# A graph kernel: routing with four or three buffers and no lag, and one comparison for eight tiles in the first walk

## The diff under test

For `conv2` and `msg` the routing has four and three buffers of `tile_hot`, `lane_far`, `lane_hi` and `lane_lo` in place of two, and PE multiplies a column in the same step in which DVE makes it (lag 0 in place of 3). In `conv1` routing keeps two buffers and its lag of 4. There DVE makes `hot` for eight tiles with one tensor_tensor, comparing the records with an f32 iota that lies in a PSUM bank (`iota_far`), in place of eight tensor_scalar on a bf16 iota in SBUF; the comparison for the ranks reads the same numbers in PSUM. In both `conv` walks DVE loads 16 block numbers at a time in place of 8.

```diff
-ROUTED = {"conv1": (2, 0, True), "conv2": (8, 2 * (T - 1), False), "msg": (6, 2 * (T - 1) + 8 * T, False)}
-ROUTE_LAG = {"conv1": 4, "conv2": 3, "msg": 3}
+ROUTED = {"conv1": (2, 0, True, 2), "conv2": (8, 2 * (T - 1), False, 4), "msg": (6, 2 * (T - 1) + 8 * T, False, 3)}
+ROUTE_LAG = {"conv1": 4, "conv2": 0, "msg": 0}
...
-    lane_far, lane_hi, lane_lo = (space[k] for k in ("lane_far", "lane_hi", "lane_lo"))
     prefix = bank[2][:, 0:NB]
+    iota_far = bank[3][:, 0:P]
...
-            per_turn, first_column, late = ROUTED[name]
+            per_turn, first_column, late, slots = ROUTED[name]
             route_at, route_lag = ROUTE_AT[name], ROUTE_LAG[name]
...
+            if routes:
+                tile_hots = [tile_hot[:, k, :] for k in range(2)]
+                tile_hots += [sb(f"{name}_tile_hot{k}", [P, KT], F16, scope)[:, :] for k in range(2, slots)]
+                lane_far = sb(f"{name}_lane_far", [P, slots, P], F32, scope)
+                lane_hi = sb(f"{name}_lane_hi", [P, slots, P], F16, scope)
...
 
+            def hots(t, c):
+
+                return t * 2 + c // HU + 1 if ranks else t * U + c + 1
+
             def route_column(t, c, k):
 
                 return (t + c // U - late) * per_turn + k
+
+            def slot_free(t, c, k):
+
+                n = route_column(t, c, k)
+                return n - k if late and k < slots else n - slots + 1
 
...
             def block_of(eng, regs, t, c):
 
-                if c % HU == 0:
-                    eng.load(regs, block_row[0:1, bass.ds(t * U + c, HU)])
-                return eng.snap(regs[c % HU], min_val=0, max_val=NB - 1)
+                if c % len(regs) == 0:
+                    eng.load(regs, block_row[0:1, bass.ds(t * U + c, len(regs))])
+                return eng.snap(regs[c % len(regs)], min_val=0, max_val=NB - 1)
...
-                                sp.wait_ge(hot_set.handle, hot_set.at(t * U + (h + 1) * HU - U))
+                                sp.wait_ge(hot_set.handle, hot_set.at(hots(t - 1, h * HU + HU - 1)))
                                 sp.sem_inc(waits_passed.handle, 1)
...
-                                ins = pe.matmul(bank[RB + q][:, 0:size], lane[:, k % 2, :], tile_hot[:, k % 2, a:a + size], start=False, stop=True,
+                                ins = pe.matmul(bank[RB + q][:, 0:size], lane[:, k % slots, :], tile_hots[k % slots][:, a:a + size], start=False, stop=True,
                                                 skip_group_check=True)
                             if half == 1:
                                 ins.then_inc(routed.handle, 1)
...
-                            pe.wait_ge(hot_set.handle, hot_set.at(t * U + c + 1))
+                            pe.wait_ge(hot_set.handle, hot_set.at(hots(t, c)))
...
-                    regs = [dve.alloc_register(f"{name}_dve_block{j}") for j in range(HU)]
+                    regs = [dve.alloc_register(f"{name}_dve_block{j}") for j in range(U if kind == "conv" else HU)]
                     if ranks:
                         dve.memset(got[:, :, width:], 1.0)
                         dve.memset(tile_hot[:, :, :], 0.0)
+                        dve.tensor_copy(iota_far, iota[:, :])
...
-                                              iota_h[:, 0:NB].unsqueeze(1).to_broadcast([P, RC, NB]), ALU.is_equal).then_inc(rank_hot_set.handle, 1)
+                                              iota_far[:, 0:NB].unsqueeze(1).to_broadcast([P, RC, NB]), ALU.is_equal).then_inc(rank_hot_set.handle, 1)
 
                     def read_place(t, c, first):
...
                                 n = route_column(t, c, k)
                                 if ranks and k == 0:
                                     dve.wait_ge(place_split.handle, place_split.at(t * 2))
-                                if late or not first or k >= 2:
-                                    if not (late and k < 2):
-                                        dve.wait_ge(routed.handle, routed.at(n - 1))
-                                    else:
-                                        dve.wait_ge(routed.handle, routed.at(route_column(t, c, 0)))
-                                dve.tensor_scalar(tile_hot[:, k % 2, :], space["tiles_h"][:, :], tile_of[:, bass.ds(first_column + n, 1)], None,
+                                if late or not first or k >= slots:
+                                    dve.wait_ge(routed.handle, routed.at(slot_free(t, c, k)))
+                                dve.tensor_scalar(tile_hots[k % slots], space["tiles_h"][:, :], tile_of[:, bass.ds(first_column + n, 1)], None,
                                                   ALU.is_equal).then_inc(tile_hot_set.handle, 1)
 
...
+                        if ranks:
+                            if s % HU == 0:
+                                here = record[s // HU][:, :, 1:2].bitcast(F32).to_broadcast([P, HU, P])
+                                dve.tensor_tensor(hot[:, s:s + HU, :], here, iota_far.unsqueeze(1).to_broadcast([P, HU, P]),
+                                                  ALU.is_equal).then_inc(hot_set.handle, 1)
+                            return
                         if kind == "msg":
                             ins = dve.tensor_scalar(hot[:, s, :], iota[:, :], word(s, 1), word(s, 2), ALU.is_equal, ALU.mult)
                         else:
...
-                                    act.activation(lane_far[:, k % 2, :], space["lane_mid"][:, :], ACT.Abs,
+                                    act.activation(lane_far[:, k % slots, :], space["lane_mid"][:, :], ACT.Abs,
                                                    bias=lane_of[:, column]).then_inc(lane_far_set.handle, 1)
-                                    if late or not first or k >= 2:
-                                        act.wait_ge(routed.handle, routed.at(n - 1 if not (late and k < 2) else route_column(t, c, 0)))
+                                    if late or not first or k >= slots:
+                                        act.wait_ge(routed.handle, routed.at(slot_free(t, c, k)))
                                         act.sem_inc(waits_passed.handle, 1)
                                     act.wait_ge(lane_far_set.handle, lane_far_set.at(n + 1))
-                                    act.activation(lane_hi[:, k % 2, :], lane_far[:, k % 2, :], ACT.Relu, bias=code_hi[:, column],
+                                    act.activation(lane_hi[:, k % slots, :], lane_far[:, k % slots, :], ACT.Relu, bias=code_hi[:, column],
                                                    scale=-float(P << LOWBITS)).then_inc(lanes_set.handle, 1)
-                                    act.activation(lane_lo[:, k % 2, :], lane_far[:, k % 2, :], ACT.Relu, bias=code_lo[:, column],
+                                    act.activation(lane_lo[:, k % slots, :], lane_far[:, k % slots, :], ACT.Relu, bias=code_lo[:, column],
                                                    scale=-float(P)).then_inc(lanes_set.handle, 1)
 
...
-        hot_set.phase_over(KT)
+        hot_set.phase_over(2 * T if ranks else KT)
```

More of the change, by code:

```diff
@@ L238, in edge_space @@
     take("tail", "tile_hot", KT, F16)
-    take("tail", "lane_far", 2 * P)
-    take("tail", "lane_hi", P, F16)
-    take("tail", "lane_lo", P, F16)
     take("tail", "hot_hi", RC * NB, BF16)
@@ L255, in edge_space @@
     space["hot_hi"] = space["hot_hi"].rearrange("p (g c b) -> p g c b", g=2, c=RC)
-    for name in ("lane_far", "lane_hi", "lane_lo"):
-        space[name] = space[name].rearrange("p (s l) -> p s l", s=2)
     return space
@@ L1098, in walk @@
                 leaky = sb(f"{name}_leaky", [P, 2, 4, HEADS], F32, scope)
+            if routes:
[3 more added lines that the diff above has]
+                lane_hi = sb(f"{name}_lane_hi", [P, slots, P], F16, scope)
+                lane_lo = sb(f"{name}_lane_lo", [P, slots, P], F16, scope)
             acc = {"conv": sums_conv, "msg": sums_msg, "cos": sums_cos, "gat": sums_gat}[kind]
             list_v = records[key].rearrange("(p c) w -> p c w", c=KT)
+            def hots(t, c):
+                return t * 2 + c // HU + 1 if ranks else t * U + c + 1
             def route_column(t, c, k):
                 return (t + c // U - late) * per_turn + k
+            def slot_free(t, c, k):
+                n = route_column(t, c, k)
+                return n - k if late and k < slots else n - slots + 1
             def route_steps(t, c, first):
@@ L1271, in _ @@
                         dve.memset(tile_hot[:, :, :], 0.0)
+                        dve.tensor_copy(iota_far, iota[:, :])
                         dve.memset(lane_hi[:, :, :], 0.0).then_inc(ones_set.handle, 1)
+                        dve.wait_ge(ones_set.handle, ones_set.at(1))
                     dve.wait_ge(blocks_in.handle, blocks_in.at(16))
```

## What the kernel has to compute

```python
def _graph_conv(h, s, d, W, b, norm_src, norm_dst):        # twice in the first layer
    h = h * norm_src
    m = jax.ops.segment_sum(h[s], d, num_segments=N)
    m = m * norm_dst
    return m @ W + b
...
msgs = edge_weight[:, None] * h[edge_src]                                   # second layer
agg = jax.ops.segment_sum(msgs, edge_dst, num_segments=N_NODES)
...
out = jax.ops.segment_sum(h_src * attn[:, None], tgt, num_segments=num_nodes)   # third layer, tgt is src
...
msg = alpha[:, :, None] * feat[src]                                         # fourth layer
rst = jax.ops.segment_sum(msg, dst, num_segments=N_NODES)
```

## Where the time went without the edit

| | |
|---|---|
| median of three runs | 13925.76 us |
| lowest to highest | 13908.6 to 13926.77 us |
| profiled execution | 13910.05 us |
| its span | 13907.9 us |
| mean granted TensorE clock | 0.864 |
| PE, DVE, ACT, POOL busy (share of the span) | 70%, 63%, 31%, 62% |

### One profiled run, no edit

One profiled execution on the slowest core, in us unless ns is written; L12 is line 12 of the kernel. 1 busy time (PEld: TensorE's weight loads), 2 busy tenths in 40 slices (PEclk: granted clock), 3 DMA queues, 4 the chain that ended last, 5 costly groups with the idle time before them and its releaser, 6 DMA issues. The chain is left out here.

```text
span 13907.9 us, 287709 instructions
## 1 busy us (share of the span) xinstructions
PE 9797.8 (70%) x54289; PEld 6373.7 (46%) x54290; DVE 8762.4 (63%) x35577; ACT 4355.2 (31%) x15647; POOL 8589.9 (62%) x8833
## 2 busy tenths in 40 slices
PE   4556666666666666667777773677777578888887
PEld 4433333343333333344444442555555356666666
DVE  5566666664444444465555556777777667777777
ACT  0011001023333333332222221333333246666653
POOL 0067777755666666627777771677777447777750
PEclk9766666669999999979999995889989668888889
DMA  0132222222222222212222221222222334444430
GB/s 21 52 83 77 76 76 77 76 76 68 64 64 64 64 64 64 64 37 53 53 53 53 53 53 29 51 54 54 54 54 54 38 89 107 108 107 108 108 83 18
DMA packets 622431, 903.90 MB, mean 65 GB/s; under 512 B 309405, under 2 KB 448957, under 8 KB 622132
## 3 DMA queue, kind: packets, MB, share of 16 engines
q0 software_dynamic: 367040, 816.32, 23.5%
q1 hardware_dynamic: 255348, 87.11, 2.5%
HBM read 845.50 MB, written 59.83 MB: 65 GB/s over the span
## 5 line engine op out<-in xcount | busy, mean ns | idle before, releaser
L1169 POOL DMA_INDIRECT conv_got<-rows_conv,conv_record x3520 | 3459.4, 983 | 1814.4 <-issue 994.3
L1371 DVE TENSOR_TENSOR sums<-sums,bank 128x128 f32 (+3 forms) x8800 | 2769.2, 315 | 1413.2 <-PE bank L1256 1131.5
L1209 PE MATMUL bank<-sums 128*128 128x512 f16 x14064 | 3375.4, 363 | 0.0
L1310 DVE TENSOR_SCALAR sums<-sums 128x1760 f16<-128x1760 f16 x1758 | 1200.4, 683 | 2216.4 <-PE bank L1209 2211.7
L1256 PE MATMUL bank<-conv_got,conv_hot 128*128 128x128 bf16 (+1 forms) x10560 | 1341.4, 244 | 1601.8 <-DVE conv_hot L1321 1143.8
L1169 POOL DMA_INDIRECT cos_got<-rows_cos,cos_record x1760 | 1667.0, 947 | 813.7 <-issue 499.9
L1169 POOL DMA_INDIRECT msg_got<-rows_msg,msg_record x1760 | 1723.9, 979 | 683.9 <-issue 524.1
L1169 POOL DMA_INDIRECT gat_got<-rows_gat,gat_record x1760 | 1677.3, 953 | 543.1 <-issue 428.9
L1256 PEld LDWEIGHTS bank<-conv_got,conv_hot 128*128 128x128 bf16 x10560 | 801.9, 105 | 2328.1 <-DVE conv_hot L1321 1397.3
L1397 ACT ACTIVATE sums<-sums 128x128 f16<-128x128 f32 x1758 | 706.3, 402 | 3535.4 <-PE bank L1209 3507.0
L1209 PEld LDWEIGHTS bank<-sums 128*128 128x128 f16 x14064 | 1275.9, 101 | 953.5 <-issue 118.5
(11 more groups left out here) (330 smaller groups left out, 15392.0 us busy)
## 6 DMA issues: line engine op xcount, KB each, us to landing
conv_got<-rows_conv,conv_record POOLq DMA_INDIRECT x3520
msg_got<-rows_msg,msg_record POOLq DMA_INDIRECT x1760
cos_got<-rows_cos,cos_record POOLq DMA_INDIRECT x1760
gat_got<-rows_gat,gat_record POOLq DMA_INDIRECT x1760
rows_gat<-gat_rows_rows SPq DMA_DIRECT2D x98, 130.0 KB, 2.1
rows_conv<-first_part SPq DMA_DIRECT2D x14, 672.0 KB, 4.4
conv_record<-records_dst SPq DMA_DIRECT2D x440, 16.0 KB
rows_cos<-cos_rows_rows SPq DMA_DIRECT2D x98, 65.0 KB, 1.9
```

The costliest lines, as they stand in the source:

```text
L1169: pool.indirect_dma_start(out=got[:, s, 0:width], out_offset=None, in_=rows, in_offset=bass.IndirectOffsetOnAxis(ap=record[s // HU][:, s % ...
L1209: ins = pe.matmul(bank[RB + q][:, 0:size], lane[:, k % 2, :], tile_hot[:, k % 2, a:a + size], start=False, stop=True, skip_group_check=True)
L1310: dve.tensor_scalar(tile_hot[:, k % 2, :], space["tiles_h"][:, :], tile_of[:, bass.ds(first_column + n, 1)], None, ALU.is_equal).then_inc( ...
L1371: dve.tensor_tensor(row, row, bank[banks[s % len(banks)]][:, 0:row.shape[-1]].unsqueeze(1), ALU.add).then_inc(added.handle, 1)
```

## A guess before measuring

With the second walk's lockstep of DVE and PE gone, GpSimd's gathers and their issue were to bound the walks. 13926 us less 507 (second walk) and 50 (first) gave about 13370 us, range 13200 to 13490.

## Measured

Change in run time: -2.5%.

The changed kernel takes 13577.84 us (median of four runs, 13546.79 to 13582.29), against 13925.15 us for the kernel before beside it: a ratio of 0.9748, 95% interval 0.9732 to 0.9765. That is 347 us off. Two of the three routed walks became shorter, and the third became longer.

A forecast was written before the change was run, and what follows sets the result against it.

The forecast's parts named there:

- both waits should go: Second walk: four buffers and no lag remove DVE's 1016 us wait for a tile_hot buffer and PE's 731 us for conv_hot.
- GpSimd's gathers bound what is left: Second walk without the waits: the densest engine bounds it; GpSimd is 0.96 us a tile busy, plus 0.27 us of issue.
- the floor of 1.28 us a tile: Second walk: falls from 1.568 to 1.28 us a tile, the third walk's pace of gather plus issue, 507 us off.
- the third walk stays: Third walk: already at its floor of 1.283 us a tile, so its time is unchanged, though DVE's 543 us wait shrinks.
- way to the other side: First and third walks: denser DVE work slows gathers by a quarter, 1144 us lost against 557 gained, near 14510 us.
- GpSimd gains where DVE reads less from SBUF: First walk: gathers run faster beside fewer SBUF-fed DVE operations, put at 0.03 us a tile, some 50 us.

## Review

### Why the prediction was right in direction and wrong in size

The forecast was 13370 us, with a range of 13200 to 13490; the kernel took 13577.84 us, against 13925.15 us before. The time fell by 347 us because the second of the three walks with routing (a walk passes over all 1760 tiles) fell from 2749 to 2365 us, by 384 us. There two buffers together with a lag of three steps had made DVE wait for PE in the step in which PE waited for DVE, 1016 and 731 us in a window of 2100 us, and GpSimd behind them 434 us for records. The change removed these waits. With two buffers and no lag the second walk took 2282 us, with four buffers and the old lag 2357 us: either part alone would have done it. That step of the prediction, "both waits should go", was right, and so was the next, that GpSimd's gathers bound what is left.

- **The step that failed is the floor of 1.28 us a tile, and with it "the third walk stays".** The forecast took the third walk's 0.98 us a gather and 0.30 us of issue as a floor that the change would leave alone, and put the second walk on it. Issue stayed at 0.30 us, but the mean gather grew to 1.04 us in both walks. The second walk came to 1.344 us a tile, 384 us off instead of 507. The third went from 1.284 to 1.336 us, 92 us lost where the forecast was none. The first gained 68 us, where 50 were put in. 384 + 68 - 92 = 360 us is nearly the 363 us between the two profiled spans; 507 + 50 = 557 us had been forecast.
- **Why the floor was wrong.** The third walk's 0.98 us a gather was taken for GpSimd's own. It was 0.945 us, the median in every walk before and after (within 2 ns), plus stretches that tile_hot caused, DVE's comparison of 1760 elements for a routed column. Undisturbed, a gather and its issue take 0.945 + 0.305 = 1.25 us. What comes on top depends on when tile_hot starts: 0.1 to 0.2 us ahead of a gather it costs it 0.40 us, 0.2 to 0.3 us into the gather 0.1 us, 0 to 0.1 us into it nothing. DVE, no longer held by PE, starts it at the costly moments: the stretches grew from 23 to 167 us in the second walk and from 63 to 155 us in the third. Less its stretches, each of the three routed walks of the changed kernel takes 2197 to 2199 us, 1.25 us a tile.
- **That it is this instruction and not a busier DVE** was shown by replacing it with a reduction of 770 ns, longer than its 684 ns, with the same waits and signals: the second walk fell from 2365 to 2200 us and the third from 2352 to 2208 us, 1.25 us a tile, with DVE busier and PE as busy per tile.
- **The prediction's way to the other side, a denser DVE that slows the gathers of the first and third walks by a quarter, did happen in the third, at a much smaller size**: 4% of its pace, not 25%; the first walk became shorter. Its cause was put wrongly, as density.
- **The first walk.** The thought that GpSimd gains where DVE reads less from SBUF was right, for the comparison for the ranks: with its second operand in SBUF it stretched 140 gathers by 0.71 us each, with it in PSUM none. Making `hot` for eight tiles at once gained nothing by itself: with it undone, and the ranks still compared with PSUM, the first walk took 2224 us against 2242. With the ranks' operand alone put back into SBUF it took 2261 us, not the 2310 of before, since that comparison then stretched 32 gathers instead of 140. By what stretched them, the gain of 68 us comes apart: 99 us from the comparison for the ranks went to nothing, and tile_hot's own stretches in this walk grew from 11 to 43 us. The forecast had put in 50 us on a guess and knew neither part; that it came near 68 is in part luck.
- **The parts of the change are not all gains.** With the third walk's routing alone put back (two buffers, lag 3), that walk fell to 2287 us and the kernel to 0.9707 of before; with two buffers and no lag in both walks the kernel took 0.9703 of before; with `hot` made tile by tile again in the first walk, 0.9680; the change as made, 0.9748.

The Trainium skill, "SBUF — State Buffer", section "Who interferes with whom", says that a `tensor_scalar` in a two-port mode takes an SBUF port pair that VectorE shares with GpSimd, and that the one that comes second waits until the first is done; that a reduction never does this on trn2; and that an instruction with at most one SBUF input outside those modes doesn't either. The traces agree in this: the stretch equals what is left of tile_hot (308 ns each on average, 459 gathers of the third walk), and there is none from the reduction and none from the comparisons that read PSUM. No run shows which mode tile_hot runs in.

What stays open: why DVE settles on other moments in the second and third walk when only the first walk's code differs (50 and 33 us shorter than in the changed kernel), and what of a gather lies at its two sensitive moments, since the trace doesn't look into a gather.

### What to carry to other kernels

A pace that is all busy time and issue of one engine is not yet that engine's floor: look at the spread of its single instructions (here 0.945 us for most, up to 1.45 us for some) and at what runs on the other engines when a long one begins. Where GpSimd issues the gathers that set the pace, prefer for DVE's long work a form that leaves the gathers alone (an operand in PSUM, a reduction) over a faster one that doesn't; tile_hot itself was not tried with an operand in PSUM. And a wait of DVE is not always a loss: with two buffers and no lag its long comparison waited 330 us (in a window of 2000 us) for PE in the second walk, off the path, fell on less costly moments, and the walk was 83 us shorter than with four buffers.

### What was not expected of the hardware

- As far as these walks show, a gather is sensitive to tile_hot at two moments only, about 0.13 and 0.82 us after its start. A tile_hot of 0.68 us that starts within 0.1 us behind the gather's start fits between them and costs nothing (60 cases in the third walk before, mean -1 ns).
- A `tensor_tensor` with both inputs in SBUF (128x784 bf16, 0.97 us) stretched gathers by 0.59 to 0.79 us, 0.71 on average, whenever it started 0.1 to 0.3 us ahead of them (126 cases in the first walk before), more than tile_hot did. Started within 0.1 us behind a gather's start, it cost 0.002 us. The Trainium skill, "SBUF — State Buffer", section "Who interferes with whom", infers that such an instruction leaves descriptor generation alone; for these indirect gathers the measurement says otherwise. The same section states that an instruction with two SBUF inputs contends with a GpSimd instruction that reads SBUF. The gathers take their row numbers from `conv_record` in SBUF, so that statement would fit; no run here separates the two.
- The lengths of the two unchanged walks agree within 1 us in the two profiles (2220.7 and 2220.6, 2213.4 and 2212.8 us), while the same code of the routed walks came out 50 and 33 us shorter in a kernel that differed from the changed one in the first walk alone.
